# A quantized feed-forward behind cross-attention: rounding of the maxima, the last tile pair, and the share of GpSimd and ScalarE in the gelu rows are changed

## The chip, the cores and the metric

One core of a Trainium2 chip. The time is device microseconds of one execution of the whole program. The medians are over several runs; the profile is of one further execution.

## The reference

4096 tokens (64 sequences of 64) of 128 features in float32, 16 heads of 8 dimensions, a hidden layer of 512.

```
x = x + attention(layernorm(x), ctx, ctx)        # q, k, v with bias, rotary q and k, softmax, output product
n = layernorm(x)
h = gelu(qlinear(n, w1, b1));  x = x + qlinear(h, w2, b2)

qlinear(a, w, b):  sa = max(|a|)/127 over the whole tensor;  sw likewise of w
                   (round(a/sa) @ round(w/sw).T + b) * (sa*sw)
```

Each of the two `qlinear` needs the largest absolute value of its whole input before the first element of it can be rounded. These two maxima are barriers across all tokens.

## The kernel before

Tokens are worked in 8 chunks of 512 (NCH), each of four tiles of 128 rows. The attention loop (lines 412, 570, 690, 853, one copy for each engine) runs over NH = 16 half chunks i. In iteration i TensorE makes the scores (`score`, L320), VectorE takes their row maxima out of PSUM (`row_max`, L756, two reductions) and splits the 32 maxima of a row into a bfloat16 part and a rest: a cast (L761) and a subtraction (L763, `split_done`). TensorE makes the transposed scores (`turned_score` L333, in two parts), turns the split maxima between the two parts (`turn_max`, L344), ScalarE copies them (L575), TensorE subtracts them from the turned scores (`shift`, L352), and ScalarE takes the exponentials (L579). The next `score` writes the banks that the exponentials read, so it waits for them (`exp_done`): the iteration is one chain around three engines. Behind the split VectorE works for earlier halves: `divide(i-1)` (L769, L772), `residual(i-2)` (L785), `moments2_of(i-2)` (L791, L794), `copy_attT(i-1)` (L779), `moments` of a later chunk of x (L729, L733, while 12+2i < 32), and `largest_x(i-3)` (L798), then the rope of a later chunk (L744, L746). TensorE's queue behind `shift` is `turn_att` (L378, waits for L772), `project` (L281), `combine` (L384, waits for the copy L779), then `turn_x` (L289) or `values` (L300), then the next `score`. GpSimd ropes one chunk's k (even i) or q (odd i) in two tensor-tensor instructions (L660, L667), waits for `split_done`, and then does small layer-norm terms (L672 to L682 for the second norm, L644 to L649 for the first) and `add_bias` (L654).

Behind the loop the last half is finished (`normalise_last`, L880 to L888): both tiles together go through weigh (L366), divide, turn, copy, combine, residual, moments on VectorE, rstd on GpSimd (L672, L674), the normalised rows on VectorE (L883), and their maximum (L887). Then the maximum over all rows (L901) is spread over the partitions by TensorE (`spread`, L460), reduced (L903), and made into a scale (L905, L907). ScalarE loads the table of gelu ahead of this (L606).

The normalised rows of chunks 0 to 7 are then scaled and rounded to bfloat16: chunk 0 by VectorE, 1 by ScalarE and VectorE, 2 to 4 scaled by GpSimd (L706) and rounded by VectorE (L919), 5 to 7 scaled (L706) and rounded (L711) by GpSimd. The first product runs over 13 units (the list UP): two of one chunk (512 columns), seven of two chunks (1024), four of four chunks (2048; these need chunks 4 to 7). A unit is a product (L478), a gelu on ScalarE (L602) and a maximum on VectorE (L924). After the last maximum comes the same spread and scale (L936, L460, L938, L940, L942).

The last stage runs over ten units of tokens: 256, 256, six times 512, 256, 256. ScalarE scales the hidden rows (L621; VectorE the first, L947), VectorE rounds them (L957), TensorE multiplies (L505), VectorE adds to the residual (`finish`, L963), and SP stores (L264).

Of the kernel before, what the change touches and what calls it, by code (L numbers as in the profile page):

```python
# [11 lines left out]
P = 128  # L12
HEADS, HD = 16, 8
SEQ = 64
# [30 lines left out]
def build(nc, x, ctxT, early, mid, late, out):  # L45
# [5 lines left out]
    UP = [(0, 1, 0), (1, 1, 0)] + [(0, 2, m) for m in range(1, MC)] + [(f, n, m) for f, n in ((2, 2), (4, 4)) for m in range(MC)]  # L51
    BY_DVE = 5
    UP_BANK = [0, 1, 2, 4, 6, 0, 2, 4, 6, 0, 4, 0, 4]
    UP_FREE = [0, 0, 0, 0, 0, 2, 3, 4, 5, 7, 9, 10, 11]
    UNITS = [(0, 0, 2), (0, 2, 2)] + [(c, 0, TPC) for c in range(1, NCH - 1)] + [(NCH - 1, 0, 2), (NCH - 1, 2, 2)]

    with ExitStack() as ctx:  # L57
# [43 lines left out]
        amax, amax1, amax_all = sb("amax", [P, NH]), sb("amax1", [P, 1]), sb("amax_all", [P, 1])  # L101
# [9 lines left out]
        def carve(words):  # L111
# [55 lines left out]
        x_scaled = sem("x_scaled")  # L167

# [6 lines left out]
        zh_dve, zh_act, hq_ready, o_psum, y_ready, y_stored = (  # L175
            sem("zh_dve"), sem("zh_act"), sem("hq_ready"), sem("o_psum"), sem("y_ready"), sem("y_stored"))
# [92 lines left out]
        def _(pe):  # L269
# [117 lines left out]

            def turn_xn2(c):
                if c == NCH - 1:
                    pe.wait_ge(last_xn2_ready, 1)  # L390
                else:
                    pe.wait_ge(xn2_ready, TPC * (c + 1))
# [3 lines left out]
                for t in range(TPC):  # L396
                    if c * TPC + t == NT - 2:
                        pe.wait_ge(last_xn2_ready, 2)
                    mm = nc.tensor.transpose(bank[4][:, t * P:(t + 1) * P], xn2[:, c * TPC + t, :], id_sb)  # L399
# [59 lines left out]
            def spread(column, b, rows):  # L459
                nc.tensor.matmul(bank[b][:, 0:P], column[:, 0:1].broadcast_to((P, P)), id_sb, start=True, stop=True,  # L460
                                 skip_group_check=True).then_inc(rows, 1)

            turn_xn2(NCH - 1)
            pe.wait_ge(amax_ready, 1)
            pe.wait_ge(attT_copied, NH)
            spread(amax1, 5, amax_rows)
            pe.wait_ge(weights_quantized, 2)
            pe.wait_ge(xnT_copied, NCH)
            pe.wait_ge(amax_bc, 1)
            pe.wait_ge(res_ready, NH)  # L470

            def up(k):
                first, count, m = UP[k]
                pe.wait_ge(q_dve, min(first + count, BY_DVE))
# [26 lines left out]
            for u, (c, first, count) in enumerate(UNITS):  # L501
                pe.wait_ge(hq_ready, u + 1)
# [11 lines left out]
        def _(act):  # L514
# [50 lines left out]
            def copy_xnT(c):  # L565
                act.wait_ge(xnT_psum, c + 1)
                act.wait_ge(scale_step, 2 * c + 2)
                nc.scalar.activation(flat_tiles(xn2, c), bank[4], ACT.Copy).then_inc(xnT_copied, 1)  # L568

            for i in range(NH):  # L570
# [24 lines left out]
                if i > 1:  # L595
                    normalise2(i - 2)
            copy_xnT(NCH - 2)
# [25 lines left out]

            act.wait_ge(h_scaled, 1)
            for u in range(1, len(UNITS)):
                scale_h(u)
# [3 lines left out]
        def _(pool):  # L630
# [38 lines left out]
            def rstd2_of(i):  # L669
# [3 lines left out]
                pool.wait_ge(eps2_added, 2 * i + 1 if i < NH - 1 else 2 * NH - 2)  # L673
# [16 lines left out]
            for i in range(NH):  # L690
# [4 lines left out]
                if i > 1:  # L695
                    moments2_of(i - 2)
# [4 lines left out]
            rstd2_of(NH - 2)  # L701
# [23 lines left out]
        def _(dve):  # L725
# [26 lines left out]
            def row_max(i):  # L752
# [8 lines left out]
                nc.vector.tensor_copy(nmx_parts[i % 2][:, :, 0:8], nmx[i % 2][:, :, :]).then_inc(hi_done, 1)  # L761
# [91 lines left out]
            for i in range(NH):  # L853
# [14 lines left out]
                if 12 + 2 * i < NT:  # L868
# [9 lines left out]
                if i == NH - 1:  # L878
                    split_b2()
            def normalise_last(i):  # L880
# [163 lines left out]
```

## Time and profile before

| | us |
|---|---|
| median of 3 runs | 205.54 (204.82 to 206.09) |
| the profiled execution, its own time | 205.01 |
| its span, first to last instruction | 203.2 |
| busy: VectorE, TensorE, ScalarE, GpSimd | 167.9, 158.9, 130.2, 98.3 |

The busy times are sums over stages with different limits, so none of them says what a stage waits for. A row of the timeline gives the start, the length, the engine and line, what is written from what with shapes, and how many instructions were merged; idle time before it and its releaser stand in brackets. A merged row's length runs from the first start to the last end. Consecutive VectorE or ScalarE instructions overlap by about 0.1 us in the records, so start to start is the pace of a queue.

### The profile page before, as it was taken

Reading aid. Unit: us, or ns where it says so; the run is one execution under the profiler, and the core shown is the slowest. Engines: PE = TensorE matmul, PEld = TensorE weight load, DVE = VectorE, ACT = ScalarE, POOL = GpSimd, SP = SyncE. Lnnn points to the kernel's source line nnn. Section 1 sums busy time; section 2 is a strip of 40 time slices with the busy share of each in tenths; the row PEclk is TensorE's granted clock in tenths of the full one; section 3 lists DMA queues with packets and bytes.
Section 4 is the critical chain, followed back from the end, with each engine's and each line's share of the span. In section 5 each row is a group of like instructions: output and inputs, shape, how many; then the busy total and the mean of one; then the engine's idle time right before and its main releaser. Section 6 shows DMA issues by size and latency. Waiting matters only on the chain. (4 is left out here: it accounts for less than half of the span.)

```text
span 203.2 us, 8179 instructions
## 1 busy us (share of the span) xinstructions
PE 158.9 (78%) x3459; PEld 110.2 (54%) x3460; DVE 167.9 (83%) x400; ACT 130.2 (64%) x188; POOL 98.3 (48%) x154
## 2 busy tenths in 40 slices
PE   0686679998899999999989999989853557356953
PEld 0244456776677767767767677667731212024751
DVE  6369657889999999998998899995955797988995
ACT  8529375395577666747757737735732897909990
POOL 8389641684765855857758448304211690000000
PEclk9999999999999999999999999999996586955698
DMA  5994721011011010010110110100000000000255
GB/s 167 288 329 167 212 94 46 16 44 56 3 55 52 6 56 29 29 42 29 42 42 16 56 45 16 60 3 3 3 0 0 2 0 0 0 0 29 78 154 155
DMA packets 13172, 12.32 MB, mean 61 GB/s; under 512 B 1488, under 2 KB 9680, under 8 KB 13136
## 3 DMA queue, kind: packets, MB, share of 16 engines
q1 hardware_dynamic: 13136, 11.81, 18.0%
q8 instruction: 27, 0.44, 1.0%
q14 instruction: 9, 0.07, 0.1%
HBM read 5.51 MB, written 2.10 MB: 37 GB/s over the span
## 5 line engine op out<-in xcount | busy, mean ns | idle before, releaser
L756 DVE TENSOR_REDUCE nmx<-banks 128x16 f32<-128x1024 f32 x32 | 37.7, 1219 | 9.8 <-PE banks L320 9.8
L579 ACT ACTIVATE hidden<-banks 128x1024 f32<-128x1024 f32 x32 | 31.0, 1021 | 11.1 <-PE banks L352 11.1
L366 PEld LDWEIGHTS banks<-v_blk,hidden 128*64 128x64 f32 x1024 | 31.2, 138 | 6.0 <-issue 5.8
L366 PE MATMUL banks<-v_blk,hidden 128*64 128x18 f32 x1024 | 32.7, 212 | 0.0
L333 PE MATMUL banks<-hidden,rows_k 32*64 32x128 f32 x1024 | 22.4, 280 | 4.3 <-DVE nmx L756 3.5
L672 POOL TENSOR_SCALAR var<-mv 128x2 f32<-128x2 f32 x16 | 3.6, 223 | 44.4 <-DVE mv L794 44.4
L320 PE MATMUL banks<-hidden,rows_q 32*64 32x256 f32 x512 | 18.9, 387 | 3.0 <-ACT hidden L579 1.7
L924 DVE TENSOR_REDUCE hmax<-hidden 128x1 f32<-128x1024 f32 (+2 forms) x13 | 18.3, 1453 | 2.5 <-ACT hidden L602 2.5
L333 PEld LDWEIGHTS banks<-hidden,rows_k 32*64 32x64 f32 x1024 | 15.1, 131 | 8.1 <-issue 5.1
L575 ACT ACTIVATE mT<-banks 128x128 bf16<-128x128 f32 x16 | 4.4, 278 | 22.8 <-PE banks L344 22.8
L621 ACT ACTIVATE hidden<-hidden,magic_sb,inv_h 128x2048 f32<-128x2048 f32 (+1 forms) x9 | 15.4, 1796 | 4.8 <-DVE inv_h L942 4.8
L602 ACT ACTIVATE hidden<-banks,b1s,s 128x1024 f32<-128x1024 f32 (+2 forms) x13 | 17.1, 1404 | 2.0 <-PE banks L478 1.3
L529 ACT ACTIVATE xn<-res,shift,rstd 128x128 f32<-128x128 f32 x32 | 13.7, 484 | 5.5 <-POOL shift L649 5.4
L478 PE MATMUL banks<-xqT,w1q 128*128 128x512 bf16 x31 | 11.0, 519 | 7.1 <-POOL xqT L711 3.0
L281 PE MATMUL banks<-hidden,early_sb 128*128 128x512 f32 x16 | 9.8, 702 | 6.7 <-DMA hidden<-in_ctxT 6.7
L505 PE MATMUL banks<-w2q,hq 128*128 128x128 bf16 x128 | 11.2, 254 | 4.9 <-DVE hq L957 4.8
L320 PEld LDWEIGHTS banks<-hidden,rows_q 32*64 32x64 f32 x512 | 10.7, 131 | 6.6 <-issue 5.5
L384 PEld LDWEIGHTS banks<-mid_sb,attT 128*128 128x128 f32 x64 | 9.0, 190 | 8.8 <-DVE attT L779 8.8
L505 PEld LDWEIGHTS banks<-w2q,hq 128*128 128x128 bf16 x128 | 9.3, 115 | 7.4 <-DVE hq L957 7.4
L568 ACT ACTIVATE xn<-banks 128x512 f32<-128x512 f32 x8 | 4.8, 597 | 11.9 <-PE banks L399 8.1
L674 POOL TENSOR_TENSOR rstd<-var,neg_half 128x2 f32<-128x2 f32 x16 | 11.5, 719 | 1.4
L535 ACT ACTIVATE xn<-res,shift,rstd 128x128 f32<-128x128 f32 x28 | 12.1, 480 | 0.0
(120 smaller groups left out, 347.4 us busy)
## 6 DMA issues: line engine op xcount, KB each, us to landing
res<-in_x SPq DMA_DIRECT2D x8, 256.0 KB, 5.3
hidden<-in_ctxT SPq DMA_DIRECT2D x8, 256.0 KB, 6.0
hidden<-rows_k SPq DMA_DIRECT2D x32, 64.0 KB, 2.3
hidden<-rows_q SPq DMA_DIRECT2D x32, 64.0 KB, 1.9
out<-res SPq DMA_DIRECT2D x6, 256.0 KB, 2.2
late_sb<-in_late SPq DMA_DIRECT2D x1, 578.0 KB, 5.8
out<-res SPq DMA_DIRECT2D x4, 128.0 KB, 1.8
mid_sb<-in_mid SPq DMA_DIRECT2D x1, 384.5 KB, 6.8
```

Source lines behind the costliest of these rows:

```text
L320: mm = nc.tensor.matmul(bank[g][e * SEQ:(e + 1) * SEQ, t * 256:(t + 1) * 256].rearrange("p (l k) -> p l k", l=LANES), rows[Q][u][rows_of(g ...
L333: nc.tensor.matmul(bank[g].rearrange("p (s x q) -> p s x q", s=2, q=SEQ)[h * SEQ:(h + 1) * SEQ, :, 2 * t + e, :], rows[K][u][rows_of(g), t ...
L366: mm = nc.tensor.matmul(bank[6][e * SEQ:(e + 1) * SEQ, (t * PAIRS + j) * VC:(t * PAIRS + j + 1) * VC], probs[i % 2][:, j // 2, j % 2, t, e ...
L505: mm = nc.tensor.matmul(bank[u % 8][:, (t - first) * P:(t - first + 1) * P], hq[u % 4][:, m, t * P:(t + 1) * P], w2q[:, m, :], start=False ...
L529: nc.scalar.activation(xn[c % 2][:, t, :], res[:, g, :], ACT.Identity, bias=shift1[:, g:g + 1], scale=rstd1[:, g:g + 1]).then_inc(xn_ready, 1)
L535: nc.scalar.activation(xn2[:, t, :], res[:, t, :], ACT.Identity, bias=shift2[:, t:t + 1], scale=rstd2[:, t:t + 1]).then_inc(xn2_ready, 1)
L579: nc.scalar.activation(probs[i % 2][:, g:g + 2, :, :, :, :].rearrange("p g s t e q -> p (g s t e q)"), scores[:, g:g + 2, :].rearrange("p ...
L602: nc.scalar.activation(hidden[:, m, first:first + count, :].rearrange("p c n -> p (c n)"), banks[:, UP_BANK[k]:UP_BANK[k] + count, :].rear ...
L621: nc.scalar.activation(hidden[:, :, c, unit_tokens(u)], hidden[:, :, c, unit_tokens(u)], ACT.Identity, bias=magic_sb[:, 0:1], scale=inv_h[ ...
L674: nc.gpsimd.tensor_tensor(rstd2[:, tiles], var2[:, tiles], neg_half[:, 0:2], ALU.pow).then_inc(rstd2_ready, 1)
L756: nc.vector.tensor_reduce(nmx[i % 2][:, g:g + 2, :].rearrange("p g x -> p (g x)"), scores[:, g:g + 2, :].rearrange("p g (x k) -> p (g x) k ...
L924: nc.vector.tensor_reduce(hmax[:, k:k + 1], hidden[:, m, first:first + count, :].rearrange("p c n -> p (c n)"), X, ALU.max, apply_absolute ...
```

## The change

- The cast of the row maxima (L761) becomes a `tensor_reduce` with max over an axis of one element. The subtraction behind it stays.
- VectorE's `moments` of a later chunk stand before `divide` in odd iterations, where they stood behind `copy_attT`. GpSimd does `moments_of` or `add_bias` before `moments2_of`. `split_b2` moves from iteration 15 to 14.
- The last half is worked tile by tile, in banks of its own, with the copy of the turned rows on ScalarE. The maxima of its last four tiles come from the largest and smallest residual of a row, the mean and rstd (`extremes`, `largest_of`); the normalised rows are written behind the maximum.
- The first product has 17 units, none wider than two chunks. VectorE rounds chunks 0 to 2 only, GpSimd 3 to 7.
- In the last stage GpSimd scales units 4, 6 and 7 in four instructions each, and ScalarE rounds these three. ScalarE scales 1, 2, 3, 5, 8, 9; VectorE rounds seven units.

```diff
-    UP = [(0, 1, 0), (1, 1, 0)] + [(0, 2, m) for m in range(1, MC)] + [(f, n, m) for f, n in ((2, 2), (4, 4)) for m in range(MC)]
-    BY_DVE = 5
+    UP = [(0, 1, 0), (1, 1, 0)] + [(0, 2, m) for m in range(1, MC)] + [(f, 2, m) for f in (2, 4, 6) for m in range(MC)]
+    BY_DVE = 3
+    POOL_SCALES = (4, 6, 7)
+    ACT_SCALES = (1, 2, 3, 5, 8, 9)
+    DVE_ROUNDS = (0, 1, 2, 3, 5, 8, 9)
...
-            weigh(NH - 1)
+            weigh_last(0, 6)
+            weigh_last(1, 0)
+            turn_att_last(0, 5)
+            turn_att_last(1, 1)
+            combine_last(0, 7)
+            combine_last(1, 2)
             turn_xn2(NCH - 2)
-            turn_att(NH - 1)
-            combine(NH - 1)
...
+            def round_h(u):
+                c = UNITS[u][0]
+                act.wait_ge(zh_pool, POOL_SCALES.index(u) + 1)
+                act.wait_ge(o_psum, u - 3)
+                nc.scalar.activation(hq[u % 4][:, :, unit_tokens(u)], hidden[:, :, c, unit_tokens(u)], ACT.Identity,
+                                     bias=neg_magic[:, 0:1]).then_inc(hq_act, 1)
...
-                if i > 1:
-                    moments2_of(i - 2)
                 if i % 2 == 1 and (i + 5) // 2 < NCH:
                     moments_of((i + 5) // 2)
                 elif i % 2 == 0:
                     add_bias(i // 2)
+                if i > 1:
+                    moments2_of(i - 2)
...
-            for c in range(2, BY_DVE + 1):
+            scale_x(2)
+            scale_x(3)
+            round_x(3)
+            for c in (4, 6):
                 scale_x(c)
-            round_x(BY_DVE)
-            scale_x(BY_DVE + 1)
-            scale_x(BY_DVE + 2)
-            round_x(BY_DVE + 1)
-            round_x(BY_DVE + 2)
+                scale_x(c + 1)
+                round_x(c)
+                round_x(c + 1)
+
+            def scale_h(u):
+                c = UNITS[u][0]
+                for m in range(MC):
+                    ins = nc.gpsimd.tensor_scalar(hidden[:, m, c, :], hidden[:, m, c, :], inv_h[:, 0:1], MAGIC, ALU.mult, ALU.add)
+                ins.then_inc(zh_pool, 1)
...
-                nc.vector.tensor_copy(nmx_parts[i % 2][:, :, 0:8], nmx[i % 2][:, :, :]).then_inc(hi_done, 1)
+                nc.vector.tensor_reduce(nmx_parts[i % 2][:, :, 0:8], nmx[i % 2][:, :, :].unsqueeze(3), X, ALU.max).then_inc(hi_done, 1)
...
+                if i % 2 == 1 and 12 + 2 * i < NT:
+                    moments(12 + 2 * i, 2)
                 if i:
                     divide(i - 1)
...
+            def extremes(i):
+                cols, n = slice(2 * (i - NH + 2), 2 * (i - NH + 3)), 5 * (i - NH + 2)
+                both = res[:, 2 * i:2 * i + 2, :]
+                mean = mv2[:, 2 * i:2 * i + 2, 0]
+                nc.vector.tensor_reduce(highest[:, cols], both, X, ALU.max).then_inc(extremes_found, 1)
+                nc.vector.tensor_reduce(lowest[:, cols], both, X, ALU.min).then_inc(extremes_found, 1)
...
+                nc.vector.tensor_tensor(above[:, cols], highest[:, cols], mean, ALU.subtract).then_inc(extremes_found, 1)
+                nc.vector.tensor_tensor(below[:, cols], mean, lowest[:, cols], ALU.subtract).then_inc(extremes_found, 1)
...
+                nc.vector.tensor_tensor(farthest[:, cols], above[:, cols], below[:, cols], ALU.max).then_inc(extremes_found, 1)
...
             residual(NH - 2)
-            divide(NH - 1)
-            copy_attT(NH - 1)
             moments2_of(NH - 2)
+            extremes(NH - 2)
+            divide_last(0, 6)
+            divide_last(1, 0)
             largest_x(NH - 3)
-            normalise_last(NH - 2)
-            residual(NH - 1)
-            moments2_of(NH - 1)
-            normalise_last(NH - 1)
+            largest_of(NH - 2)
+            residual_last(0, 7)
+            residual_last(1, 2)
+            moments_last(0)
+            moments_last(1)
+            extremes(NH - 1)
+            largest_of(NH - 1)
 
             dve.wait_ge(scale_step, NH)
             nc.vector.tensor_reduce(amax1[:, :], amax[:, :], X, ALU.max).then_inc(amax_ready, 1)
+            normalise_last()
...
+            round_h(3)
+            finish(2)
+            finish(3)
+            finish(4)
+            round_h(5)
+            finish(5)
+            finish(6)
+            round_h(8)
+            finish(7)
+            round_h(9)
+            finish(8)
+            finish(9)
```

## Rows read from the trace of the kernel before

**Rows 1.** Chain that ended last, in order of time: start, us, what

```profile
159.00 3.14 POOL xn L706 x4
...
172.23 8.87 DVE hmax L924 x4
...
186.12 9.94 ACT hidden L621 x5
```

**Rows 2.** Timeline of iteration 6: VectorE, GpSimd, TensorE's weight load

```profile
67.78 2.36 DVE L756 TENSOR_REDUCE nmx<-banks 128x16 f32<-128x1024 f32 x2 [0.33 <-PE banks L320]
...
70.03 1.27 POOL L667 TENSOR_TENSOR rows_k<-by_cosk,by_sink 128x512 f32<-128x512 f32 x1
70.18 1.16 DVE L761 CAST nmx_parts<-nmx 128x32 bf16<-128x32 f32 x1
...
71.61 0.10 PEld L344 LDWEIGHTS banks<-id_bf,nmx_parts 128*128 128x128 bf16 x1 [0.87 <-DVE nmx_parts L763]
```

**Rows 3.** Timeline of iteration 7 and the first reduction of iteration 8

```profile
76.25 2.35 DVE L756 TENSOR_REDUCE nmx<-banks 128x16 f32<-128x1024 f32 x2 [0.37 <-PE banks L320]
...
78.64 0.35 DVE L761 CAST nmx_parts<-nmx 128x32 bf16<-128x32 f32 x1
...
79.38 0.10 PEld L344 LDWEIGHTS banks<-id_bf,nmx_parts 128*128 128x128 bf16 x1 [0.17 <-DVE nmx_parts L763]
...
81.31 0.48 DVE L729 BATCH_NORM_STATS2 stats<-res 128x6 f32<-128x128 f32 x2
...
82.70 1.12 PE L320 MATMUL banks<-hidden,rows_q 32*64 32x256 f32 x32 [0.24 <-ACT hidden L579]
...
83.92 1.23 DVE L756 TENSOR_REDUCE nmx<-banks 128x16 f32<-128x1024 f32 x1 [0.33 <-PE banks L320]
```

**Rows 4.** Timeline: first and last of the six casts longer than 0.45 us

```profile
21.68 0.74 DVE L761 CAST nmx_parts<-nmx 128x32 bf16<-128x32 f32 x1
...
126.49 0.57 DVE L761 CAST nmx_parts<-nmx 128x32 bf16<-128x32 f32 x1
```

**Rows 5.** Timeline behind the loop, up to the scale of x

```profile
145.17 0.20 DVE L820 CAST b_hi<-late_sb 3x128 bf16<-3x128 f32 x1
...
146.14 2.05 PE L366 MATMUL banks<-v_blk,hidden 128*64 128x18 f32 x64
...
147.03 0.40 DVE L785 TENSOR_TENSOR res<-banks,res 128x256 f32<-128x256 f32 x1
...
148.24 0.36 DVE L769 RECIPROCAL rden<-banks 128x32 f32<-128x32 f32 x1 [0.80 <-PE banks L366]
...
148.63 0.42 DVE L772 TENSOR_TENSOR att<-banks,rden 128x256 f32<-128x256 f32 x1
...
153.18 0.49 DVE L791 BATCH_NORM_STATS2 stats<-res 128x6 f32<-128x128 f32 x2
...
154.28 0.71 POOL L674 TENSOR_TENSOR rstd<-var,neg_half 128x2 f32<-128x2 f32 x1
...
155.66 0.42 DVE L887 TENSOR_REDUCE amax<-xn 128x1 f32<-128x256 f32 x1
...
156.11 0.17 DVE L901 TENSOR_REDUCE amax<-amax 128x1 f32<-128x16 f32 x1
...
157.69 0.16 DVE L907 RECIPROCAL inv_x<-sx 128x1 f32<-128x1 f32 x1
```

**Rows 6.** Timeline of the first product: GpSimd, VectorE, ScalarE

```profile
163.84 1.36 POOL L706 TENSOR_SCALAR xn<-xn,inv_x 128x512 f32<-128x512 f32 x2
165.18 2.96 POOL L711 TENSOR_SCALAR xqT<-xn 128x512 bf16<-128x512 f32 x2
166.13 4.58 DVE L924 TENSOR_REDUCE hmax<-hidden 128x1 f32<-128x1024 f32 x4
...
170.14 7.91 ACT L602 ACTIVATE hidden<-banks,b1s,s 128x2048 f32<-128x2048 f32 x4 [1.32 <-PE banks L478]
```

**Rows 7.** Timeline of the last stage, ScalarE and the last round of VectorE

```profile
182.89 15.42 ACT L621 ACTIVATE hidden<-hidden,magic_sb,inv_h 128x1024 f32<-128x1024 f32 x9 [4.85 <-DVE inv_h L942]
...
199.14 0.68 DVE L957 TENSOR_SCALAR hq<-hidden 128x1024 bf16<-128x1024 f32 x1
```

More of the change, by code:

```diff
@@ L100, in build @@
         gelu_gap = sb("gelu_gap", [1, 1])
-        amax, amax1, amax_all = sb("amax", [P, NH]), sb("amax1", [P, 1]), sb("amax_all", [P, 1])
+        amax, amax1, amax_all = sb("amax", [P, NH + 2]), sb("amax1", [P, 1]), sb("amax_all", [P, 1])
+        highest, lowest, above, below, farthest = (sb(n, [P, 4]) for n in ("highest", "lowest", "above", "below", "farthest"))
         hmax, hmax1, hmax_all = sb("hmax", [P, len(UP)]), sb("hmax1", [P, 1]), sb("hmax_all", [P, 1])
@@ L386, in combine, with spread, spread_x @@
                 mm.then_inc(wo_done, 1)
+            def spread(column, b, rows):
+                nc.tensor.matmul(bank[b][:, 0:P], column[:, 0:1].broadcast_to((P, P)), id_sb, start=True, stop=True,
+                                 skip_group_check=True).then_inc(rows, 1)
+            def spread_x():
+                pe.wait_ge(amax_ready, 1)
+                pe.wait_ge(attT_copied, NH)
+                spread(amax1, 5, amax_rows)
             def turn_xn2(c):
[L389 to L392, printed above, removed]
+                pe.wait_ge(xn2_ready, min(TPC * (c + 1), NT - 2))
                 if c == 0:
@@ L453, in _, with weigh_last @@
                     turn_xn2(turned_early(i) + 1)
-            weigh(NH - 1)
-            turn_xn2(NCH - 2)
-            turn_att(NH - 1)
-            combine(NH - 1)
-            def spread(column, b, rows):
-                nc.tensor.matmul(bank[b][:, 0:P], column[:, 0:1].broadcast_to((P, P)), id_sb, start=True, stop=True,
-                                 skip_group_check=True).then_inc(rows, 1)
+            def weigh_last(t, b):
+                if t == 0:
+                    pe.wait_ge(exp_done, 2 * NH)
+                    pe.wait_ge(att_ready, NH - 1)
+                for j in range(PAIRS):
+                    for e in range(2):
+                        mm = nc.tensor.matmul(bank[b][e * SEQ:(e + 1) * SEQ, j * VC:(j + 1) * VC],
+                                              probs[(NH - 1) % 2][:, j // 2, j % 2, t, e, :],
+                                              v_blk[(NCH - 1) % 3][:, HB + 2 * t + e, j, :],
+                                              start=True, stop=True, skip_group_check=True)
+                mm.then_inc(pv_done, 1)
@@ new lines, in turn_att_last, with combine_last @@
+            def turn_att_last(t, b):
+                pe.wait_ge(att_ready, NH + t)
+                nc.tensor.transpose(bank[b][:, 0:P], att[(NH - 1) % 2][:, t, :], id_sb).then_inc(attT_psum, 1)
+            def combine_last(t, b):
+                pe.wait_ge(attT_copied, NH + t)
+                if t == 0:
+                    pe.wait_ge(res_ready, NH - 1)
+                nc.tensor.matmul(bank[b][:, P:2 * P], attT[(NH - 1) % 2][:, t, :], w_o, start=True, stop=True,
+                                 skip_group_check=True).then_inc(wo_done, 1)
@@ L970, in _ @@
             dve.wait_ge(h_step, 2)
-            for u in range(len(UNITS)):
-                round_h(u)
-                if u:
-                    finish(u - 1)
-            finish(len(UNITS) - 1)
+            round_h(0)
+            round_h(1)
+            finish(0)
+            round_h(2)
+            finish(1)
+            round_h(3)
[10 more added lines that the diff above has]
+            finish(9)
 def kernel(**inputs):
```

99 lines of the change are left out of this document (69 added, 30 removed).

## The prediction

> **What bounds the kernel now.** I read the page's slices first, then the chain that ended last, then the timeline of each stretch that the chain passes. The chain shows three limits behind the attention loop [rows 1]: GpSimd preparing the rows of x, VectorE taking maxima of four units at 2.22 us each, and ScalarE scaling the hidden rows. The reader is to see that these are three different engines in three stretches, so the 83% of VectorE says little.
>
> The loop was read next, as two neighbouring iterations on the timeline. Both have the same work on the path, yet from reduction to reduction iteration 6 takes 76.25 - 67.78 = 8.47 us and iteration 7 takes 83.92 - 76.25 = 7.67 us [rows 2, 3]. The difference is the cast. In iteration 6 it took 1.16 us, from 70.18 to 71.34, and GpSimd's addition ran from 70.03 to 71.30: the cast ends with it. In iteration 7 it took 0.35 us. TensorE's turn of the split maxima comes 0.78 us behind the reductions in iteration 7 (79.38 - 78.60) and 1.47 us behind them in iteration 6 (71.61 - 70.14). In iteration 7 TensorE has the first half of the turned scores in front of the turn and would not be ready sooner.
>
> **The cast becomes a reduction.** From the end of the reductions to the turn pass 0.78 us whatever the cast does, as long as the cast and the gaps and the subtraction around it (0.04 + cast + 0.04 + 0.19 + 0.05 us) stay under that: a cast up to 0.45 us is free. Six of the sixteen are longer: the first 0.74, four of 1.15, 1.16, 1.15 and 0.98 in iterations 4, 6, 8 and 10, and the last 0.57 [rows 4]. What they have over 0.45 is 0.29 + 0.70 + 0.71 + 0.70 + 0.53 + 0.12 = 3.05 us, all on the chain. The price of a reduction over one element with 32 results isn't in the trace. The bound from below is 0.17 us, the reduction of 16 elements to one (L901) [rows 5]; from above 0.42 us, the one of 256 elements (L887) [rows 5]. Both are under 0.45, so either gives the same sum. No reduction over SBUF data in the trace is longer when GpSimd works beside it: four maxima of 1024 take 4.58 us with GpSimd's rounds beside them [rows 6]. I take the whole 3.05 us. What is late next is the turn behind TensorE's own queue.
>
> **The subtraction behind it** reads two SBUF tiles. It always came after a finished GpSimd addition, so no row shows it beside one. I expect that it doesn't meet one in the new order either. In iteration 6 GpSimd's rope ended 1.16 us behind the reductions, because `moments2_of` and `moments_of` stood in its queue until 68.7 while ScalarE had delivered the turned keys at 67.6. In the new order `moments_of` starts about 2 us sooner, with its input ready behind VectorE's `moments`, and the queue is empty when the turned keys come. So the rope's two additions of 1.27 us end some 0.3 us ahead of the reductions. The same holds for `add_bias` in even iterations, which now runs directly behind the split: there the rope's end moves to about the end of the reductions.
>
> **`moments` ahead of `divide`**, in iterations 1, 3, 5, 7, 9. The pair takes 0.6 us of VectorE's queue (the 0.48 us of L729, [rows 3], and the two aggregates, overlapped). Behind it wait `divide`, `residual`, `moments2_of` and the copy L779, for that `combine` waits on TensorE, and behind `combine` stand `turn_x` and the next `score`. The split comes 0.17 us sooner (0.35 against 0.18), so the copy is 0.44 us later. `score` waited 0.24 us for the exponentials at 82.70 [rows 3]; that is the cover. The cost is 0.44 - 0.24 = 0.20 us five times: 1.0 us. Bounds: 0.5 us where back-to-back matmuls overlap by 0.1, 2.2 us where nothing covers it.
>
> **`split_b2` one iteration earlier** costs 1.9 us (145.17 to 147.03, [rows 5]) of VectorE's queue in iteration 14. VectorE idled 2.2 us there ahead of the last row maxima, waiting for TensorE, so it is hidden; without the cover it would give back up to 1.9.
>
> **The last half, tile by tile.** Before, the scale of x was ready at 157.85, 11.71 us behind the start of the last weighing at 146.14 [rows 5]. After, on the same clock: `residual(14)` no longer stands behind `split_b2` and runs at 145.7 to 146.1, its moments (0.49 + 0.30) to 146.9. `extremes` is two reductions of 256 elements at a pace of 0.33 and three tiny operations at about 0.16: 1.15 us, to 148.0. The first tile is weighed at 147.2 (half of 2.05), so `extremes` costs 0.8 us on the path. Dividing one tile is about 0.65 us (less than the 0.36 + 0.42 of two tiles), then 0.3 for the turn, 0.3 for ScalarE's copy, 0.4 for the product. The second tile follows 0.35 us behind: its product is there at 150.3. Residual, statistics and the aggregates take VectorE to 151.5. GpSimd's rstd takes 1.05 us with the addition ahead of it (0.71, [rows 5]), to 152.6, and hides the second `extremes`. `largest_of` and the last reduction end at 153.0. From the end of L901 at 156.28 to the scale at 157.85 passed 1.57 us: the scale comes at 154.6. The gain is 3.3 us; the normalised rows are written in the shadow of the spread. Bounds: 2.0 if each of the new waits costs 0.1 more, 3.6 if `extremes` is cheaper.
>
> **The first product.** Before, the last maximum ended at 181.10, 23.25 us behind the scale. The units of four chunks waited for GpSimd's last round at 168.1 (ScalarE idle 1.32 us, [rows 6]), and VectorE then paid 8.87 us [rows 1] behind the first of them. After, GpSimd has five rounds instead of three: from 1.15 us behind the scale, six scales at 0.68 to 0.8 and five rounds at 1.48 to 1.64 make 11.8 us, so chunks 6 and 7 are ready at 12.9. ScalarE, at 1.10 us a unit, comes to their units at about 15.6. That is a cover of over 2 us; without it each microsecond would be lost whole. VectorE's third maximum starts when its gelu ends, 4.4 us behind the scale as before and 0.3 more, as ScalarE's scaling of chunk 1 now stands behind the last copy of x. Fifteen maxima at 1.13 us (the pace in the 4.58 us of [rows 6]) end at 4.7 + 16.95 = 21.65. The gain is 1.6 us (bounds 0.8 and 2.2).
>
> **The last stage.** ScalarE has nine instructions in both kernels: 15.42 us [rows 7]. Three of them become rounds of the same size, with a bfloat16 result; I take the same price, as nothing on ScalarE shows another. So the stage doesn't get shorter by three rounds of VectorE, only by what VectorE was late at its end: ScalarE ended at 198.31, and the last round started at 199.14 [rows 7], 0.8 us later, behind a round and a `finish`. After, this queue is free and the last round starts some 0.2 us behind ScalarE: 0.6 us gained (bounds 0 and 0.8). GpSimd's twelve scales at 0.68 make 8.2 us, and some wait for a round of VectorE that started first, as the first scale of x did (0.95 instead of 0.69). ScalarE wants the last of them at 11.1 us, and I find it at about 11: no stall, and no room.
>
> **The sum**, against the profiled execution's own time of 205.01: - 3.05 + 1.0 - 3.3 - 1.6 - 0.6 = -7.55, 197.5 us. The median of the runs was 0.5 us above that execution, so the forecast is 198.0 us.
>
> **Rivals.**
>
> A, the wait moves from the cast to the subtraction. GpSimd's addition would hold the subtraction until its end, and the turn would come as late as before. For it: the cast in iteration 6 ends with the addition. Against it: it needs the rope to end over 0.5 us behind the reductions, and the new order should end it sooner. Then the 3.05 us stay away: 201.1 us. In the Trainium skill, the page "SBUF — State Buffer", section "Who interferes with whom", says that a cast in a two-port mode contends with GpSimd, that a reduction never does on trn2, and that a tensor-tensor with both inputs in SBUF contends with a GpSimd instruction that reads SBUF. For the cast the trace agrees, with 1.16 against 0.18 us; for the subtraction no run here shows it, and by the page this rival follows wherever the two meet.
>
> B, VectorE's new order in the odd iterations costs its whole 0.44 us or more: 5 x 0.44 = 2.2 instead of 1.0, 199.2 us. For it: `score` stands behind everything on TensorE. Against it: 0.24 us of idle time ahead of it.
>
> C, the last half gains only half. Twelve small instructions with waits between three engines, each estimated from larger ones; `extremes` ahead of the division is a cost I may have too low. 1.6 us gained instead of 3.3: 199.7 us.
>
> D, slower than before. GpSimd becomes the bound of the last stage. Its scales write float32 in place like L706; if they ran at the price of L711, 1.48 us, twelve would take 17.8 us and with the waits behind VectorE some 20, where ScalarE needs them by 11.1. ScalarE would wait some 9 us with two scales still behind: about 206.5 us. It begins to cost from 0.93 us a scale and decides from about 1.6 us, waits included. Against it: same shape and types as L706 at 0.68.
>
> **How the numbers follow.** The sum as worked out 0.54, A 0.11, B 0.14, C 0.14, D 0.03, several gains at their upper bounds 0.04. In A, B and C alone the time is still more than 1% under 205.54. The likeliest one's own range is 196.8 to 199.2. The range that leaves out D, most of A and half of the upper-bound case is 196.3 to 200.5. About 1% (2 us) is what a measurement of this kernel tells from no change. Faster by over 1%: 0.94; within it: 0.03 (A, B and C together); slower: 0.03 (D).
>
> **What the profile would show.** The reductions in the place of the casts at about 0.18 us, all sixteen; the period of even iterations at 7.7 instead of 8.47; a subtraction over 0.3 us would be A. `score` in odd iterations with no idle time ahead of it, and a period of 7.9, for the cost of `moments`. The scale of x some 8.5 us behind the start of the last weighing. ScalarE without an idle stretch in the 17 gelus. The last maximum 21.7 us behind the scale. In the last stage ScalarE's nine instructions without a gap, and twelve GpSimd scales at 0.7 us; a gap ahead of ScalarE's third round is D beginning. The prediction is wrong where the loop's pace doesn't change or where one of the three stages keeps its old length.

## The result, and the profile after

| | before | after |
|---|---|---|
| median of 4 runs, us | 205.62 (204.82 to 206.09) | 200.01 (197.45 to 200.71) |
| ratio, 95% interval | | 0.969 (0.959 to 0.979) |
| the profiled execution: own time, span | 205.01, 203.2 | 200.27, 198.5 |
| busy: VectorE, TensorE, ScalarE, GpSimd | 167.9, 158.9, 130.2, 98.3 | 161.3, 161.1, 132.0, 114.7 |

The change made the kernel 3.1% faster: faster as forecast, and 2 us less than forecast. Medians are over all executions, but ratios leave out slow ones (over 1.5% above the fastest of the same kernel), so a ratio can differ from the quotient of two medians. The two profiled executions, cut at the ends of the row maxima (L756, now L824), at the scale of x and at the scale of the hidden rows:

| stretch | before | after | difference | forecast |
|---|---|---|---|---|
| start to the row maxima of iteration 0 | 21.64 | 21.35 | -0.3 | 0 |
| iteration 0 to 1 | 9.27 | 10.53 | +1.3 | -0.3 |
| iteration 1 to 15 | 111.22 | 108.34 | -2.9 | -2.8 + 1.0 |
| to the scale of x | 15.71 | 12.84 | -2.9 | -3.3 |
| to the last maximum of the first product | 23.24 | 21.91 | -1.3 | -1.6 |
| to the scale of the hidden rows | 1.77 | 1.77 | 0 | 0 |
| last stage | 20.37 | 21.75 | +1.4 | -0.6 |

So the last half and the first product gained nearly what they should, the loop gained 1.1 us more than its net 1.8, and the last stage became longer.

Iteration 6 on the timeline after, the rows that answer to [rows 2]:

```profile
68.07 2.35 DVE L824 TENSOR_REDUCE nmx<-banks 128x16 f32<-128x1024 f32 x2 [0.41 <-PE banks L327]
...
69.22 1.27 POOL L724 TENSOR_TENSOR rows_k<-by_cosk,by_sink 128x512 f32<-128x512 f32 x1
70.46 0.19 DVE L829 TENSOR_REDUCE nmx_parts<-nmx 128x32 bf16<-128x32 f32 x1
70.68 0.19 DVE L831 TENSOR_TENSOR nmx_parts<-nmx,nmx_parts 128x32 bf16<-128x32 f32 x1
71.20 0.10 PEld L351 LDWEIGHTS banks<-id_bf,nmx_parts 128*128 128x128 bf16 x1 [0.17 <-issue]
```

The turn comes 0.78 us behind the row maxima (71.20 - 70.42) instead of 1.47. But GpSimd's second rope addition now ends at 70.49, where the copy of the maxima begins (70.46): they hardly meet, and the subtraction begins 0.19 us behind it. In iteration 0, whose order the change left alone, they do meet:

```profile
20.83 1.26 POOL L724 TENSOR_TENSOR rows_k<-by_cosk,by_sink 128x512 f32<-128x512 f32 x1
...
21.38 0.19 DVE L829 TENSOR_REDUCE nmx_parts<-nmx 128x32 bf16<-128x32 f32 x1
21.60 0.54 DVE L831 TENSOR_TENSOR nmx_parts<-nmx,nmx_parts 128x32 bf16<-128x32 f32 x1
```

The reduction runs beside the addition at its 0.19 us, and the subtraction, 0.19 us elsewhere, lasts 0.54 us and ends with the addition (20.83 + 1.26 = 22.09, against 22.14). That is rival A of the prediction, in a place where it costs little.

The last stage: ScalarE, one line over all of GpSimd's scales (shortest, median and longest in ns), and VectorE's `finish` of unit 4 and round of unit 5. They answer to [rows 7]:

```profile
185.93 1.99 ACT L675 ACTIVATE hq<-hidden,neg_magic 128x2048 bf16<-128x2048 f32 x1
189.41 2.00 ACT L675 ACTIVATE hq<-hidden,neg_magic 128x2048 bf16<-128x2048 f32 x1 [1.49 <-POOL hidden L784]
```

```profile
L784 POOL TENSOR_SCALAR hidden<-hidden,inv_h x12: 687/690/1737, 176.8 to 187.7; 128x512 f32<-128x512 f32 x12
```

```profile
186.54 0.75 DVE L1073 SCALAR_TENSOR_TENSOR res<-banks,s,res 128x512 f32<-128x512 f32 x1 [0.57 <-PE banks L542]
187.21 1.61 DVE L1067 TENSOR_SCALAR hq<-hidden 128x2048 bf16<-128x2048 f32 x1
```

ScalarE waits 1.49 us for GpSimd ahead of its round of unit 7. GpSimd's scales last 0.69 us alone and up to 1.74: five of the twelve are longer, from 1.25 us on, and each of these five ran beside VectorE's scale or one of its rounds. The round of unit 5 lasted 1.61 us instead of 1.23 and was issued late: unit 5 was scaled at 186.02, but `finish(4)` stood ahead and waited for TensorE.

For the first product the chain that ended last has, in the place of the four maxima of [rows 1]:

```profile
157.97 17.00 DVE hmax L1039 x15
```

Fifteen maxima back to back at 1.13 us, with no wait for GpSimd between them. The first of them starts 4.9 us behind the scale of x, when its gelu on ScalarE ends.

### The profile page after: what moved, and what is told of

Its sections match the earlier page's. It is cut to its first block, busy times and chain, and to the rows that moved or that the text cites. A ratio compares the mean times of both kernels' runs of the same rounds, so it can differ in the third digit from the quotient of the medians.

```text
span 198.5 us, 8216 instructions
## 1 busy us (share of the span) xinstructions
PE 161.1 (81%) x3459; PEld 112.3 (57%) x3460; DVE 161.3 (81%) x409; ACT 132.0 (67%) x196; POOL 114.7 (58%) x170
## 4 chain that ended last, share of the span: by engine, by line
PE 52%; DVE 27%; issue 7%; ACT 4%; DMA 4%; POOL 3%; SPq 1%; DVEq 0%; POOLq 0%; ACTq 0%
DVE hmax L1039 9%; PE banks L340 8%; PE banks L373 8%; PE banks L327 8%; PE banks L288 6%; DVE nmx L824 6%; PE banks L542 5%; PE banks L307 4%; PE banks L391 3%; PE banks L385 3%; DVE hq L1067 2%; DMA hidden<-in_ctxT 2%; PE banks L359 2%; ACT hidden L617 2%; DMA hidden<-rows_q 1%
## 5 line engine op out<-in xcount | busy, mean ns | idle before, releaser
L824 DVE TENSOR_REDUCE nmx<-banks 128x16 f32<-128x1024 f32 x32 | 37.7, 1218 | 7.1 <-PE banks L327 7.0
L373 PEld LDWEIGHTS banks<-v_blk,hidden 128*64 128x64 f32 x960 | 29.2, 138 | 5.8 <-issue 5.8
L373 PE MATMUL banks<-v_blk,hidden 128*64 128x18 f32 x960 | 30.7, 212 | 0.0
L1039 DVE TENSOR_REDUCE hmax<-hidden 128x1 f32<-128x1024 f32 (+1 forms) x17 | 18.4, 1147 | 1.1 <-ACT hidden L649 1.1
L784 POOL TENSOR_SCALAR hidden<-hidden,inv_h 128x512 f32<-128x512 f32 x12 | 12.5, 1062 | 10.7 <-DVE inv_h L1052 10.7
L649 ACT ACTIVATE hidden<-banks,b1s,s 128x1024 f32<-128x1024 f32 (+1 forms) x17 | 18.1, 1185 | 0.6 <-remote 0.2
L717 POOL TENSOR_TENSOR by_sinq<-turnedq,early_sb 128x512 f32<-128x512 f32 x8 | 10.2, 1274 | 12.6 <-ACT turnedq L559 12.6
L512 PE MATMUL banks<-xqT,w1q 128*128 128x512 bf16 x31 | 9.8, 431 | 7.1 <-POOL xqT L768 2.6
L542 PEld LDWEIGHTS banks<-w2q,hq 128*128 128x128 bf16 x128 | 10.9, 127 | 7.2 <-DVE hq L1067 7.0
L711 POOL TENSOR_TENSOR res<-res,att_bias 128x512 f32<-128x512 f32 x8 | 10.2, 1272 | 7.7 <-DVE nmx_parts L831 7.7
L717 POOL TENSOR_TENSOR by_sink<-turnedk,early_sb 128x512 f32<-128x512 f32 x8 | 10.2, 1273 | 6.0 <-ACT turnedk L559 6.0
```

What stands on the lines that cost most here:

```text
L373: mm = nc.tensor.matmul(bank[6][e * SEQ:(e + 1) * SEQ, (t * PAIRS + j) * VC:(t * PAIRS + j + 1) * VC], probs[i % 2][:, j // 2, j % 2, t, e ...
L542: mm = nc.tensor.matmul(bank[u % 8][:, (t - first) * P:(t - first + 1) * P], hq[u % 4][:, m, t * P:(t + 1) * P], w2q[:, m, :], start=False ...
L649: nc.scalar.activation(hidden[:, m, first:first + count, :].rearrange("p c n -> p (c n)"), banks[:, UP_BANK[k]:UP_BANK[k] + count, :].rear ...
L717: nc.gpsimd.tensor_tensor(by_sin[n][:, :].rearrange("p (b s) -> p b s", s=SEQ), turned[n][:, :].rearrange("p (b s) -> p b s", s=SEQ), sin_ ...
L824: nc.vector.tensor_reduce(nmx[i % 2][:, g:g + 2, :].rearrange("p g x -> p (g x)"), scores[:, g:g + 2, :].rearrange("p g (x k) -> p (g x) k ...
L1039: nc.vector.tensor_reduce(hmax[:, k:k + 1], hidden[:, m, first:first + count, :].rearrange("p c n -> p (c n)"), X, ALU.max, apply_absolute ...
```

## Experiments

All stretches below are cut as in the table. The kernel before ran beside each group; over all groups its executions went from 202.61 to 208.98 us.

**The reduction alone.** In the kernel before:

```diff
-                nc.vector.tensor_copy(nmx_parts[i % 2][:, :, 0:8], nmx[i % 2][:, :, :]).then_inc(hi_done, 1)
+                nc.vector.tensor_reduce(nmx_parts[i % 2][:, :, 0:8], nmx[i % 2][:, :, :].unsqueeze(3), X, ALU.max).then_inc(hi_done, 1)
```

> The kernel before with only its cast of the row maxima turned into the reduction over one element; everything keeps its old order, so in iterations 4, 6, 8 and 10 GpSimd's second rope addition still ends 0.9 to 1.2 us behind the row maxima. My theory since the trace of the changed kernel (its subtraction took 0.54 and 0.35 us where it met that addition, 0.19 elsewhere): the subtraction takes over the wait. Then the reductions are all at 0.19 us, the subtractions of these iterations last 0.9 to 1.1 us, the even periods stay at 8.3 to 8.7 us, and the time is within 0.5 us of before. Rival, the way my forecast counted it (the reduction alone removes the wait): subtractions at 0.19, even periods 7.77, about 3 us less.

Measured: 203.82 us against 205.07, ratio 0.991 (0.986 to 0.996). Iterations 1 to 15 took 109.72 us instead of 111.22 (and 111.18 in the second profile of the old loop, in the run of the first product alone). Iteration 6 on its timeline:

```profile
70.42 1.27 POOL L667 TENSOR_TENSOR rows_k<-by_cosk,by_sink 128x512 f32<-128x512 f32 x1
70.76 0.19 DVE L761 TENSOR_REDUCE nmx_parts<-nmx 128x32 bf16<-128x32 f32 x1
70.98 0.76 DVE L763 TENSOR_TENSOR nmx_parts<-nmx,nmx_parts 128x32 bf16<-128x32 f32 x1
...
71.79 0.10 PEld L344 LDWEIGHTS banks<-id_bf,nmx_parts 128*128 128x128 bf16 x1 [0.47 <-DVE nmx_parts L763]
```

All sixteen reductions took 0.18 to 0.19 us, and the four subtractions 0.75 to 0.77 us: the wait moved, as the theory had it. It was wrong about the amount. The subtraction no longer comes behind a held cast but is held itself, and ends with the addition (71.69, against 71.74), so one instruction and a gap leave the path: the long periods went from 8.45 and 8.46 to 8.08 and 8.11 us, and 1.5 of the 3 us came. The reduction by itself gives half of what the forecast booked to it.

**The order alone.** In the kernel before:

```diff
                 pool.wait_ge(split_done, i + 1)
-                if i > 1:
-                    moments2_of(i - 2)
                 if i % 2 == 1 and (i + 5) // 2 < NCH:
                     moments_of((i + 5) // 2)
                 elif i % 2 == 0:
                     add_bias(i // 2)
+                if i > 1:
+                    moments2_of(i - 2)
...
+                if i % 2 == 1 and 12 + 2 * i < NT:
+                    moments(12 + 2 * i, 2)
                 if i:
                     divide(i - 1)
...
-                if 12 + 2 * i < NT:
+                if i % 2 == 0 and 12 + 2 * i < NT:
                     moments(12 + 2 * i, 2)
```

> The kernel before with only the new order in the loop: VectorE's moments ahead of divide in odd iterations, GpSimd's moments_of and add_bias ahead of moments2_of; the cast stays a cast. Theory (the order removes the meeting of rope and split, the form of the copy hardly matters): casts at 0.18 to 0.3 us but in two or three iterations, even periods at 7.7 to 7.9 instead of 8.3 to 8.7, about 2.5 us less than before. Rival (the form matters): casts stay at 1 us in the even iterations, time as before.

Measured: 201.33 us, ratio 0.982 (0.975 to 0.988). Iterations 1 to 15 took 108.49 us, within 0.15 of the whole change, with every cast but those of iterations 0 and 13 at 0.18 us. Iteration 6:

```profile
66.17 2.36 DVE L756 TENSOR_REDUCE nmx<-banks 128x16 f32<-128x1024 f32 x2 [0.41 <-PE banks L320]
...
67.32 1.27 POOL L667 TENSOR_TENSOR rows_k<-by_cosk,by_sink 128x512 f32<-128x512 f32 x1
68.56 0.18 DVE L761 CAST nmx_parts<-nmx 128x32 bf16<-128x32 f32 x1
```

The addition ends at 68.59 and the cast isn't held. The order does nearly all of the loop's gain. The edit reorders two queues, VectorE's and GpSimd's, and no run has one of them alone: in odd iterations `moments_of` on GpSimd needs what VectorE's `moments` writes, so the shares of the two aren't separated.

**The changed kernel with its cast back.** The edit is that of the first experiment turned round.

> The changed kernel with the cast back in the place of the reduction over one element. Theory of the order: within 0.5 us of the changed kernel (about 199.5 to 200 us), as the additions that the split still meets (iterations 0 and 13) hold the subtraction there anyway. Rival (the reduction is what saves the loop): 2.5 to 3 us slower than the changed kernel.

Measured: 199.40 us (197.40 to 202.83), ratio 0.968 (0.960 to 0.976). Iterations 1 to 15 took 108.76 us against 108.34. That is 0.4 us, but the nine profiled executions with the new order and the reduction went from 108.31 to 108.96 us themselves. So with the order in place, no gain of the reduction is shown.

**The last stage as before.** In the changed kernel:

```diff
-    POOL_SCALES = (4, 6, 7)
-    ACT_SCALES = (1, 2, 3, 5, 8, 9)
-    DVE_ROUNDS = (0, 1, 2, 3, 5, 8, 9)
+    POOL_SCALES = ()
+    ACT_SCALES = (1, 2, 3, 4, 5, 6, 7, 8, 9)
+    DVE_ROUNDS = (0, 1, 2, 3, 4, 5, 6, 7, 8, 9)
...
+            for u in range(len(UNITS)):
+                round_h(u)
+                if u:
+                    finish(u - 1)
+            finish(len(UNITS) - 1)
```

> The changed kernel with the last stage as before: ScalarE scales units 1 to 9, VectorE rounds all ten, GpSimd does nothing there. Theory (GpSimd's share made the stage longer, because its scales and VectorE's rounds held one another and ScalarE waited 1.5 us for unit 7): the stage from the scale of the hidden rows to the end goes from 21.8 back to about 20.3 us, and the time to about 198.5 us. Rival (TensorE's lower granted clock at the start of that stage made it longer, whoever rounds): still about 21.5 us and a time of 200.

Measured: 198.72 us, ratio 0.967 (0.960 to 0.974). The last stage took 20.39 us, the 20.37 of before. TensorE's granted clock began this stage at its lower level (0.50) in the kernel before, the changed one and this one, so that beginning isn't what made it longer. The changed kernel's last stage, left as it is, took 21.40 to 22.09 us in four profiled executions, so this part of the change costs 1.0 to 1.7 us.

**What makes the last stage longer**, in three steps on the changed kernel. First GpSimd's scales are left out, so units 4, 6 and 7 stay unscaled:

```diff
-                act.wait_ge(zh_pool, POOL_SCALES.index(u) + 1)
...
-            pool.wait_ge(h_scaled, 1)
-            for u in POOL_SCALES:
-                scale_h(u)
```

> The changed kernel without GpSimd's twelve scales in the last stage: units 4, 6 and 7 are left unscaled (so their output isn't the reference's), and ScalarE rounds them without that wait. All else as in the changed kernel. Theory (the mutual holding of GpSimd's scales and VectorE's rounds made ScalarE 1.5 us late): ScalarE's nine instructions run without a gap in 15.3 us, VectorE's rounds of unit 0 and 5 take 0.68 and 1.23 instead of 1.00 and 1.61 us, and the last finish starts 17.1 us behind the scale of the hidden rows instead of 19.05. Rival (VectorE's new order with TensorE's lower clock): the gap stays, or the last finish is still 18.5 or later.

Then VectorE's round of unit 5 is moved:

```diff
             finish(3)
-            finish(4)
             round_h(5)
+            finish(4)
             finish(5)
```

> The changed kernel with VectorE's round of unit 5 one place ahead, before finish(4), so that it need not wait for TensorE's unit 4. If the order alone let the round fall onto GpSimd's last scale: the round starts 9.3 instead of 10.5 us behind the scale of the hidden rows, GpSimd's scale of 1.65 us moves to an earlier one, and the last finish comes at about 18.0. If GpSimd loses one round's length wherever the round falls: ScalarE's gap ahead of unit 7 stays at 1 us or more, 18.8 to 19.2.

And both edits together:

> e5 and e6 together: no scales on GpSimd (units 4, 6, 7 left unscaled, so their output isn't the reference's), and VectorE's round of unit 5 ahead of finish(4). The last finish came at 19.05 us in the changed kernel, at 18.40 without the scales, at 18.51 with the sooner round. If both causes are real and separate: 17.1 to 17.5. If one hides the other: 18.3.

One profiled execution each. Times from the scale of the hidden rows:

| | ScalarE's gap | ScalarE ends | last `finish` starts |
|---|---|---|---|
| before | none | 15.45 | 17.68 |
| changed | 1.49 | 16.94 | 19.05 |
| no scales | none | 15.17 | 18.40 |
| round of unit 5 sooner | 1.50 | 16.95 | 18.51 |
| both | none | 15.18 | 16.75 |

Neither theory stood alone. Without the scales ScalarE ran through, yet the end came only 0.65 us sooner. VectorE there:

```profile
185.62 0.75 DVE L1069 SCALAR_TENSOR_TENSOR res<-banks,s,res 128x512 f32<-128x512 f32 x1 [0.46 <-PE banks L542]
186.29 1.22 DVE L1063 TENSOR_SCALAR hq<-hidden 128x2048 bf16<-128x2048 f32 x1
189.49 0.75 DVE L1069 SCALAR_TENSOR_TENSOR res<-banks,s,res 128x512 f32<-128x512 f32 x1 [1.98 <-PE banks L542]
191.15 0.75 DVE L1069 SCALAR_TENSOR_TENSOR res<-banks,s,res 128x512 f32<-128x512 f32 x1 [0.90 <-PE banks L542]
```

Unit 5 was scaled at 185.20 and rounded from 186.29, behind `finish(4)`, that waited for TensorE. TensorE had been idle meanwhile, and then had units 5, 6 and 7 to do together: `finish(5)` waited 1.98 us for it. With both edits the same places read:

```profile
184.49 1.23 DVE L1063 TENSOR_SCALAR hq<-hidden 128x2048 bf16<-128x2048 f32 x1
185.83 0.75 DVE L1069 SCALAR_TENSOR_TENSOR res<-banks,s,res 128x512 f32<-128x512 f32 x1
187.04 1.64 DVE L1069 SCALAR_TENSOR_TENSOR res<-banks,s,res 128x512 f32<-128x512 f32 x2 [0.46 <-PE banks L542]
```

TensorE's clock goes with this order. In the changed kernel it had come back to full speed 8.7 us behind the scale; TensorE was then idle for 2.2 us, waiting for unit 5, and the clock was at 0.50 again when it went on. The first row is the changed kernel, the second the one with both edits (stretch, length, busy us and count of TensorE, weight load, VectorE, ScalarE and GpSimd, clock, share and rate of the DMAs):

```profile
188.80:192.20 3.40, 3.32 (x32) 3.33 (x33) 0.77 (x2) 2.79 (x2) 0.57 (x1) 0.50 0.08 23
```

```profile
187.40:190.80 3.40, 2.19 (x33) 1.67 (x30) 2.54 (x5) 3.11 (x3) 0.00 (x0) 1.00 0.77 231
```

All five profiled executions with the round behind `finish(4)` (the changed kernel twice, without the scales, with the cast back, with the extremes moved) have such a second stretch of 3.4 us at 0.50, and none of the other nine has it. An idle time alone doesn't bring it: with the round of unit 5 sooner and the scales kept, TensorE was idle for 2.0 us a little later, and the clock stayed at 1.00. How much of the order's price is the clock's isn't separated by these runs.

With the sooner round alone, ScalarE is held as long as before it:

```profile
188.86 2.00 ACT L675 ACTIVATE hq<-hidden,neg_magic 128x2048 bf16<-128x2048 f32 x1 [1.50 <-POOL hidden L784]
```

GpSimd loses about as much to VectorE wherever that round falls: the scale that it met lasted 1.67 us here and 1.65 in the changed kernel. So there are two causes, 0.65 and 0.54 us when either is taken away alone and 2.30 together: each one alone is enough to keep the end late. The two small numbers are weak, from one execution each: the changed kernel's second profile has its last `finish` at 18.71 us, 0.34 sooner than the first without any edit. The 2.30 us are far outside that. What the forecast had promised of this stage, 0.6 us under before, comes only when both are gone (0.9 us here, 16.75 against 17.68, in a kernel that leaves out the scales).

**Two units for GpSimd.** GpSimd scales units 4 and 7, unit 6 goes back to ScalarE and VectorE, and the round of unit 5 stands before `finish(4)`:

```diff
-    POOL_SCALES = (4, 6, 7)
-    ACT_SCALES = (1, 2, 3, 5, 8, 9)
-    DVE_ROUNDS = (0, 1, 2, 3, 5, 8, 9)
+    POOL_SCALES = (4, 7)
+    ACT_SCALES = (1, 2, 3, 5, 6, 8, 9)
+    DVE_ROUNDS = (0, 1, 2, 3, 5, 6, 8, 9)
...
-            finish(4)
             round_h(5)
+            finish(4)
+            round_h(6)
```

> The changed kernel with GpSimd scaling units 4 and 7 only; ScalarE scales unit 6 and VectorE rounds it, and VectorE's round of unit 5 stands before finish(4). GpSimd has eight scales to do by 11.1 us, so one or two held by a round no longer matter: ScalarE without a gap ahead of unit 7, last finish 17.1 to 17.5 us behind the scale of the hidden rows, the time about 198.2 us, the best of all so far. If GpSimd is late even so (its fourth scale was ready at 5.3 us, when ScalarE wanted it at 5.2): a gap of up to 0.3 us at unit 4, 17.6.

Measured: 197.92 us, ratio 0.968 (0.958 to 0.977). ScalarE has no gap ahead of unit 7:

```profile
183.43 4.07 ACT L668 ACTIVATE hidden<-hidden,magic_sb,inv_h 128x2048 f32<-128x2048 f32 x2
187.41 1.98 ACT L675 ACTIVATE hq<-hidden,neg_magic 128x2048 bf16<-128x2048 f32 x1
```

The last `finish` starts at 17.03 us and the stage takes 19.73, 0.6 under before. To see this beside the changed kernel on one chip, both ran again:

> The changed kernel itself once more, beside the next one on the same chip: 199 to 200.5 us. Its last stage again 21.5 to 22 us long, with a gap of 1.5 us ahead of ScalarE's round of unit 7. Between its executions the first two iterations should differ by up to 2 us with TensorE's clock there, as between those of the kernel before.

> The same kernel as e7 (GpSimd scales units 4 and 7, VectorE's round of unit 5 before finish(4)), beside the changed kernel on the same chip: 2.0 us (1%) under it, as the last stages differ by 21.75 against 19.73 us. If the 2 us were a difference between chips or executions, the two come within 0.5 us.

Measured: the changed kernel 199.96 us, 0.974 (0.968 to 0.979) of before; the one with two units 197.52 us, 0.964 (0.958 to 0.969). Their last stages took 21.40 and 19.72 us in the profiled executions, ScalarE's gap was again 1.47 us in the first and absent in the second. The version with two units is the best of the study, 2.4 us under the changed kernel by medians.

**The extremes behind the divisions.**

```diff
-            extremes(NH - 2)
             divide_last(0, 6)
             divide_last(1, 0)
+            extremes(NH - 2)
```

> The changed kernel with the extremes of half 14 behind the two divisions of the last half instead of ahead of them. My forecast had them cost 0.8 us on the path. If so, the scale of x comes 12.0 to 12.3 us behind the last row maxima instead of 12.85. If VectorE is the bound from the last residuals on, whatever the order: within 0.2 us of 12.85, with its idle time ahead of the residual of tile 30 gone.

In its one profiled execution the scale of x came 13.04 us behind the last row maxima against 12.84. The division starts 0.6 us sooner (145.44, where it stood at 146.05), but the residual of tile 30 then waits behind what was moved: it runs at 148.46 instead of 147.91.

```profile
145.44 0.26 DVE L977 RECIPROCAL rden<-banks 128x16 f32<-128x16 f32 x1 [0.41 <-PE banks L474]
...
148.46 0.28 DVE L985 TENSOR_TENSOR res<-banks,res 128x128 f32<-128x128 f32 x1
```

In this order VectorE has no idle time ahead of that residual; in the changed kernel it has 0.39 us. So taking the extremes off the way to the division gains nothing. It may cost more than 0.2 us: the unmoved order came at 12.57 and 12.58 us in the three executions whose clock from 142 to 150 us (0.96 to 0.98) was like the 0.98 here.

**The first product alone,** in the kernel before: the new UP, UP_BANK, UP_FREE and BY_DVE, GpSimd's new order, and `round_x(2)` ahead of the maxima.

> The kernel before with only the new first product: 17 units of at most two chunks, VectorE rounds chunks 0 to 2, GpSimd 3 to 7. My forecast took 1.6 us for this part inside the changed kernel, 0.3 of it lost to ScalarE's late scaling of chunk 1 behind the new last half. If that holds, the stretch from the scale of x to the last maximum goes from 23.2 to 21.3 us here (21.9 in the changed kernel). If the 0.3 us isn't from there: 21.6 to 21.9. The time 1.5 to 2 us under before.

Measured: from the scale of x to the last maximum 21.41 us instead of 23.24, so 1.8 us gained alone, and 0.5 of it is missing in the changed kernel. The time was 203.99 us against 206.14, the ratio 0.996 (0.992 to 1.000): by that alone the gain wouldn't be seen. In its profiled execution the first iterations took it back, 11.16 us from iteration 0 to 1 instead of 9.27.

## Why the forecast came near, step by step

Part of it is luck. The profiled execution gained 4.7 us where the sum had 7.55. The last stage fell short by 2.0 us, iteration 0 to 1 by 1.6, the last half by 0.4 and the first product by 0.3; against this the loop gained 1.1 us more than its net forecast, mostly because a cost of 1.0 us that had been booked never came. With that cost the time would have been about 201.0 us (an estimate, 200.01 + 1.0), above the range that ended at 200.5.

**The cast becomes a reduction: 3.05 us.** The amount was right and the cause wrong. Iterations 1 to 15 gained 2.9 us, but the reduction alone gives 1.5 and the order alone 2.7. The step that failed is "I take the whole 3.05 us" for the reduction: I booked to it what the new order of the two queues brings. The sentence on the subtraction behind it, that it would not meet the rope in the new order, held in twelve of the fourteen iterations that have a rope, and is the true reason. It held by less than forecast: in iterations 4 to 10 the addition ended 0.05 to 0.07 us behind the row maxima, not 0.3 ahead in the even ones, and 0.2 us ahead of the subtraction. Where they do meet, the rule that the prediction quotes from the Trainium skill, "SBUF — State Buffer", "Who interferes with whom", agrees with the trace: a subtraction of two SBUF tiles lasted 0.76 us beside an addition against 0.19, and the reductions stayed at 0.19. Rival A's own price was too high, since a subtraction that waits itself is cheaper than one behind a waiting cast: 1.5 us of the 3 come anyway.

**`moments` ahead of `divide`: 1.0 us.** It cost nothing: the periods in question are 7.67 us before and 7.67 to 7.69 after. In iteration 7 the copy for `combine` came 0.36 us later and `turn_x` ended 0.32 us later, but `score` started 4.10 us behind the row maxima in both kernels: the idle 0.24 us took most of it, and back-to-back products of TensorE, which overlap by about 0.1 us in the records, the rest. The term of 1.0 us was the wrong one here, and rival B falls with it.

**`split_b2` in iteration 14** was hidden: the period of iteration 14 is 7.67 us in both.

**The last half: 3.3 us.** It gained 2.9. The 0.8 us price of `extremes` on the path wasn't there (moving them didn't help). The missing 0.4 goes with TensorE's granted clock behind the loop, 0.87 of full speed from 142 to 150 us in the changed kernel. In the execution of the kernel with both edits of the last stage, which is the same up to there, it stayed at 1.00, and the scale came at 12.26 us, 3.45 under before; so it did in the one without the scales. The seven others with this order of the last half had 0.81 to 0.98 and 12.57 to 12.87 us. The first row is the changed kernel, the second that one; the number before the last two is the clock:

```profile
142.00:150.00 8.00, 6.41 (x99) 4.88 (x84) 6.52 (x30) 5.06 (x10) 3.01 (x10) 0.87 0.01 2
```

```profile
142.00:150.00 8.00, 5.55 (x84) 4.32 (x84) 6.38 (x29) 5.99 (x12) 3.46 (x10) 1.00 0.01 2
```

**The first product: 1.6 us.** 1.3 in the changed kernel and 1.8 alone. The 0.3 us for ScalarE's late scaling of chunk 1 is 0.5: the third gelu ends 4.88 us behind the scale of x, against 4.39 in the kernel before.

**The last stage: 0.6 us gained.** This is the step that failed, by 2.0 us: it lost 1.4. The forecast had seen ScalarE's last GpSimd unit at "about 11: no stall, and no room", and it came at 12.64. I had counted GpSimd's holds from one row where a scale of x lasted 0.95 beside a VectorE instruction of 0.43 us; VectorE's rounds here are 1.23 us, and twelve scales took 12.5 instead of 8.2 plus some 3. Rival D named the mechanism and a threshold of 0.93 us a scale, waits included; the measured mean is 1.06 us. It began, and didn't decide. And I took VectorE's new order as free, where `finish(3)` and `finish(4)` ahead of the round of unit 5 made it wait for TensorE, which then worked three units at once, mostly at its lower clock.

**Iteration 0 to 1** was in the sum only with the 0.29 us of its cast. In the changed kernel's profiled execution it took 10.53 us, in the same kernel's second profile 9.11. TensorE's clock from 22 to 28 us (columns as above) was 0.50 and 1.00:

```profile
22.00:28.00 6.00, 5.77 (x99) 3.29 (x99) 1.66 (x9) 2.22 (x3) 1.36 (x2) 0.50 0.77 228
```

```profile
22.00:28.00 6.00, 4.79 (x111) 2.69 (x111) 2.20 (x9) 5.06 (x9) 3.40 (x3) 1.00 0.63 194
```

Over all fourteen profiled executions the row maxima of iteration 1 ended at 30.0 to 31.0 us where this clock was 1.00 (six executions, with the old and the new loop), and at 31.3 to 32.7 us where it was 0.50 to 0.72 (eight).

In the changed kernel's first profile TensorE had been idle for 2.48 us ahead of this, waiting for DMAs that copy roped rows (`hidden<-rows_q`), against 1.75 us in executions with the full clock; but with the reduction alone the clock was low there behind an idle time of 0.89 us, so this wait isn't shown to be the cause. A low clock there showed also with the first product alone, an edit of the kernel before, so it isn't of the whole change. What brings it in some executions stays open.

## What to carry to other kernels

An instruction that is held by another engine's work is best cured by asking why they meet: here an order of the two queues that lets GpSimd's second addition end about as the row maxima do brought 2.7 us, while the form that wasn't held brought 1.5, because the instruction behind it was held instead. Before an engine gets a share of a stage, its pace must be counted with every instruction of the other engine that can hold it, at that stage's lengths; twelve scales of 0.69 us became 1.06 in the mean. In a queue written out by hand, an instruction that waits for a slow engine must not stand ahead of one whose input is ready and that the same slow engine needs. And two causes of a late end can each hide the other, so both must be taken away at once to see their price.

## What the runs showed of the hardware

- A VectorE `tensor_reduce` over SBUF with 32 results took 0.19 us beside a GpSimd addition and without one; the cast took 0.18 alone and up to 1.16, and a subtraction of two SBUF tiles 0.19 alone and up to 0.77, both ending with the addition.
- GpSimd's scale of 512 float32 elements took 0.69 us alone and up to 1.74 beside VectorE's rounds of 1.23 us. The holding went the other way too: a round lasted 1.61 instead of 1.23 us in one execution, and 1.25 and 1.42 in two others.
- ScalarE's round with a bfloat16 result took 1.99 us against 2.08 of the scale with a float32 one, over 2048 elements. The scale also reads one operand more for each row (`inv_h`), so the type isn't shown to be the reason.
- TensorE's granted clock fell to 0.50 a second time in the last stage in the five executions with a late round of unit 5 and in none of the nine others; with it, 32 products kept TensorE busy for 3.32 us, where 33 took 2.19 at 1.00.
